# The last rsqrt ahead of the pair's output on GpSimd, and the last unit's output chain on VectorE

## The chip, the cores and the metric

The kernel runs on one core of a Trainium2 chip. The core has a matrix engine (TensorE, PE in the rows), a vector engine (VectorE, DVE), a scalar engine for activations (ScalarE, ACT), a general engine (GpSimd, POOL) and an engine that here only issues transfers (SyncE, SP). Each engine works through its own list of instructions in order; they meet through semaphores. The metric is the time of one execution on the device, in microseconds; lower is better. Where several runs are told of, the median is given.

## The reference, cut to what matters

The reference is one transformer layer with modulation: an attention block, then a mixture of four expert encoder layers, of which each batch element uses its best two. There are 16 batch elements of 256 tokens with 128 features.

```python
mod = (_silu(L0_c) @ L0_wmod).reshape(...)            # six rows for each batch element
h = _layernorm(x) * (1 + ca) + sa
x = x + ga * attn(h)                                   # 16 heads of 8 features
h = _layernorm(x) * (1 + cb) + sb
x = x + gb * sum over the two best experts e of weight[e] * encoder_layer_e(h)

# encoder_layer:
x = _layernorm(x + attention(x)) * n1w + n1b
ff = relu(x @ l1w.T + l1b) @ l2w.T + l2b               # 512 hidden features
return _layernorm(x + ff) * n2w + n2b
```

What matters below is the end of an encoder layer, `_layernorm(x + ff) * n2w + n2b`, and what follows it: times the expert's weight, summed over the two experts, times `gb`, plus `x`.

## The kernel before, in words

The work is cut into 48 units. Units 0 to 15 are the attention block of the 16 batch elements ('a'); units 16 to 47 are the 32 encoder layers ('f'), two for each batch element, which are called a pair here. A tile of a unit is 128 partitions by two halves of 128 features, since the 256 tokens are two blocks of 128.

The units are pipelined: step u computes the scores of unit u, prepares unit u+4, ends the attention of unit u-1 (`post`), runs the feed-forward part of unit u-2 (`ffn`) and writes out unit u-3 (`tail`). Each engine has its own list, written out by `walk`, which calls that engine's `body` once for each step. Most steps are in two hardware loops; the first and last ones stand written out one by one. The last steps are u = 48, 49 and 50: at u = 48 only `post` (unit 47), `ffn` (46) and `tail` (45) are left, at 49 `ffn` (47) and `tail` (46), at 50 `tail` (47) alone. So from step 49 on nothing is left beside the last unit's own chain of work, except the output of the units before it. In the encoder count v = unit - 16, so the last three are v = 29, 30 and 31; v = 28 and 29 make a pair, and v = 30 and 31 the last one.

The order within a step is the order in which `body` lists the parts. No planner moves anything at run time. On PE, ACT and DVE the slots c = 0 to 15 of `SLOTS_F` (lines 98 to 110) give each part a place in the step; on GpSimd the parts come as they stand in its `body` (from line 526).

The parts that the change and the prediction touch:

- `rsqrt(n, count)` on GpSimd (lines 530 to 539) waits for the statistics of norm n and makes `rstd` in two small operations, an addition of epsilon into `veps` (L532) and a power of -0.5 (L539). n is "r" for the first norm of an encoder layer and "f" for the second one.
- `normalise(n, ...)` on VectorE (L766 to L771) waits for that and does (x - mean) * rstd, one operation for each half (both at L770). With "r" it writes `xh2` (shown as `xh<-x,mv_r,rstd_r`), with "f" it writes `xh3`, which shares the tile `h` (shown as `h<-xh,mv_f,rstd_f`).
- In a step's list GpSimd does `rsqrt("f")`, then for the feed-forward unit `nb` (L583) and `yres` in two operations (L586, L587; shown as h2t), then `resid` for the next unit (L593), then the output of the tail unit, and last `rsqrt("r")`.
- The output of a tail unit on GpSimd is `xh3 * n2w` (L598) and `+ n2b` (L599) into `o1` (shown as z). For the first unit of a pair the product with the expert's weight follows, into `ow` (L603). For the second unit four more follow: times the weight (L606), plus `ow` (L607), times `gb` (L609), plus `x` into `y` (L612; `y` shares the tile xn). Each raises the semaphore `s_fin`; SyncE then stores `y` (L486).
- On VectorE a step begins with `x3 = ffn + yres` (L788), its statistics (L756), the first norm of the next unit at slot 3 (L770), the join of the statistics at slot 6 (L763), the last norm at slot 9 (L770), and at slot 15 the residual of the attention (L816) with its statistics and join.
- On PE the last unit's feed-forward part is two transposes (L999), hidden layer in two groups of four products (L1055), and the second layer as sixteen products (L1061), with ACT operations in between (`y1T` L676, `hid` L685).

Before, the last lines of GpSimd's list at step 48 read, cut to their order:

```python
if f.post == 'f':
    ... resid ...
if f.tail == 'f':
    pool.wait_ge(s_xh3, v + 1)
    ... the output of unit v, six operations at step 48 ...
if f.post:
    rsqrt("r", w + 1)
```

Of the kernel before, what the change touches and what calls it, by code (L numbers as in the profile page):

```python
# [38 lines left out]
P = 128  # L39
# [56 lines left out]
def due(kind, name, c):  # L96

    return kind is not None and c == {'a': SLOTS_A, 'f': SLOTS_F}[kind].get(name)
# [43 lines left out]
class Step:  # L142


    def __init__(self, u, m, t=None, k=0, phase=None):
        self.u, self.m = u, m

        def has(d):
            return phase is not None or 0 <= u + d < U

        def kind(d):
            if phase is not None:
                return phase
            return 'a' if u + d < UA else 'f'
        self.scores = kind(0) if has(0) else None
        self.maxima = has(2)
        self.maxrow = kind(1) if has(1) else None
        self.stack = kind(3) if has(3) else None
        self.prep = kind(4) if has(4) else None
        self.ahead = kind(5) if has(5) else None  # L160
        self.post = kind(-1) if has(-1) else None
        self.ffn = kind(-2) if has(-2) else None
        self.tail = kind(-3) if has(-3) else None

        if phase == 'f':
            self.pb, self.wb = 2 * t + (k + 7) // 2, 2 * t + (k + 2) // 2
            self.fb = 2 * t + (k + 1) // 2
            self.tb, self.ts = 2 * t + k // 2, k % 2
        elif phase is None:
            self.pb, self.wb = (u + 4 - UA) // 2, (u - 1 - UA) // 2  # L170
            self.fb = (u - 2 - UA) // 2
            self.tb, self.ts = (u - 3 - UA) // 2, (u - 3 - UA) % 2
        if self.prep == 'a':
            self.pb = u + 4
        self.xb = u + 5
        if self.post == 'a':
            self.wb = u - 1
        if self.ffn == 'a':
            self.fb = u - 2
        self.nqk = clip(u + 4, 0, U)  # L180
        self.nmrow = clip(u + 2, 0, U)
# [30 lines left out]
def program(nc, x_d, c_d, wmod_d, aw_d, acol_d, arow_d, wq_d, wp_d, row_d, gw_d, gb_d, out_d):  # L212
    with ExitStack() as ctx:
# [287 lines left out]
        def _(pool):  # L501
# [24 lines left out]
            def body(f):  # L526
                u, m = f.u, f.m
                p, w, z = u + 4, u - 1, u - 2

                def rsqrt(n, count):  # L530
                    pool.wait_ge(s_var[n], count)
                    ch.link(g.tensor_tensor(veps[n][:], mv[n][:, :, 1], epsc[:], ALU.add))  # L532
                    if n == "x":

                        ch.link(g.tensor_tensor(nmr[:], mv[n][:, :, 0], minus[:], ALU.mult))
                        ch.link(g.tensor_tensor(rstd[n][:], veps[n][:], halfc[:], ALU.pow))
                        g.tensor_tensor(nmr[:], nmr[:], rstd[n][:], ALU.mult).then_inc(s_rstd[n], 1)
                    else:
                        g.tensor_tensor(rstd[n][:], veps[n][:], halfc[:], ALU.pow).then_inc(s_rstd[n], 1)  # L539

                def split():

                    pool.wait_ge(s_qk, p + 1)
                    first, second, third = (parts[:, m % 2, :, i] for i in range(PARTS))
                    ch.link(g.tensor_tensor(rem[:], qk[:], first, ALU.subtract))  # L545
                    ch.link(g.tensor_tensor(second, qk[:], first, ALU.subtract))  # L546
                    g.tensor_tensor(third, rem[:], second, ALU.subtract).then_inc(s_parts, 1)  # L547

                if f.prep == 'a':
                    if isinstance(u, int):  # L550
                        for i, (lo, hi) in enumerate(MOD_ROWS):
                            if p == lo:
                                pool.wait_ge(s_mod[i], 16 * (hi - lo))
                    if isinstance(u, int) and u == -4:
                        pool.wait_ge(s_w, 80)
                    if isinstance(u, int) and u == 0:
                        pool.wait_ge(s_x[1], 16)

                    pool.wait_ge(s_xh, p + 1)
                    ge(pool, s_xn, p)  # L560
                    ch.link(g.tensor_tensor(h[:], xh[:], modrow(f.pb, CA), ALU.mult))
                    g.tensor_tensor(h[:], h[:], modrow(f.pb, SA), ALU.add).then_inc(s_h, 1)
                    rsqrt("h", p + 1)
                    pool.wait_ge(s_h, p + 1)
                if f.tail == 'f':
                    rsqrt("f", u - 2 - UA)
                if f.prep == 'f':
                    pool.wait_ge(s_xTe, f.pb + 1)
                    ge(pool, s_vp, p)
                    alone(pool)  # L570
                    g.tensor_copy(hT[:], h2T[:, bass.ds(f.pb, 1)].rearrange("p b s -> p (b s)")).then_inc(s_hTf, 1)
                if f.ffn == 'a':

                    pool.wait_ge(s_xh2, z + 1)
                    ge(pool, s_xTe, z)
                    alone(pool)
                    ch.link(g.tensor_tensor(h2t[:], xh2[:], modrow(f.fb, CB), ALU.mult))  # L577
                    alone(pool)
                    g.tensor_tensor(h2t[:], h2t[:], modrow(f.fb, SB), ALU.add).then_inc(s_h2, 1)
                if f.ffn == 'f':  # L580
                    v, r = z - UA, (m + 2) % RING

                    ch.link(g.tensor_tensor(nb[:], rows[:, r, R_N1B - 1], rows[:, r, R_L2B - 1], ALU.add))  # L583
                    pool.wait_ge(s_xh2, z + 1)
                    ge(pool, s_x3, v)
                    ch.link(g.tensor_tensor(yres[:], xh2[:], bc(rows[:, r, R_N1W - 1]), ALU.mult))  # L586
                    g.tensor_tensor(yres[:], yres[:], bc(nb[:]), ALU.add).then_inc(s_yres, 1)  # L587
                if f.post == 'f':

                    pool.wait_ge(s_wp, 32 * (w - UA + 1))  # L590
                    ge(pool, s_xh2, w)
                    alone(pool)
                    g.tensor_tensor(resid[:], at(h2, f.wb), bc(rows[:, (m + 3) % RING, R_OB - 1]), ALU.add).then_inc(s_resid, 1)  # L593
                if f.tail == 'f':
                    v, r = u - 3 - UA, (m + 1) % RING

                    pool.wait_ge(s_xh3, v + 1)
                    ch.link(g.tensor_tensor(o1[:], xh3[:], bc(rows[:, r, R_N2W - 1]), ALU.mult))  # L598
                    ch.link(g.tensor_tensor(o1[:], o1[:], bc(rows[:, r, R_N2B - 1]), ALU.add))  # L599
                    alone(pool)  # L600
                    weight = gwt[:, bass.ds(2 * f.tb + f.ts, 1)].rearrange("p (t d) -> p t d", d=1).broadcast_to([P, NT, D])
                    if f.ts == 0:
                        g.tensor_tensor(ow[:], o1[:], weight, ALU.mult).then_inc(s_fin, 1)  # L603
                        pool.wait_ge(s_fin, v + 1)
                    else:
                        ch.link(g.tensor_tensor(o1[:], o1[:], weight, ALU.mult))  # L606
                        ch.link(g.tensor_tensor(o1[:], ow[:], o1[:], ALU.add))  # L607
                        alone(pool)
                        ch.link(g.tensor_tensor(o1[:], o1[:], modrow(f.tb, GB), ALU.mult))  # L609
                        ge(pool, s_y, 16 * f.tb)  # L610
                        alone(pool)
                        g.tensor_tensor(y[:], o1[:], at(x, f.tb), ALU.add).then_inc(s_fin, 1)  # L612
                if f.prep == 'a':

                    ch.link(g.tensor_tensor(z1[:], h[:], bc(arow[:, 1]), ALU.add))
                    ch.link(g.tensor_tensor(z1[:], z1[:], modrow(f.pb, GA), ALU.mult))
                    alone(pool)
                    g.tensor_tensor(at(x, f.pb), z1[:], at(x, f.pb), ALU.add).then_inc(s_z, 1)
                if f.ahead == 'a':
                    rsqrt("x", p + 2)  # L620
                if f.prep:
                    split()
                if f.post:
                    rsqrt("r", w + 1)
            def gate(n):
                if n == 1:
# [98 lines left out]
        def _(dve):  # L725
# [47 lines left out]
            def at(t, b):  # L773
                return t[:, bass.ds(b, 1)].rearrange("p b t d -> p (b t) d")

            def body(f):
                u, m = f.u, f.m
                p, w, z, q = u + 4, u - 1, u - 2, u + 1
# [2 lines left out]
                for c in range(CH):  # L781
# [69 lines left out]
                    if due(f.tail, "last norm", c):  # L851
                        ge(dve, s_fin, v)
                        normalise("f", v + 1, x3, xh3, s_xh3)
                    if due(f.prep, "h sums", c):
                        join("h", h_sums)
                    if due(f.prep, "h norm", c):
# [273 lines left out]
```

## Time and profile before

| | |
|---|---|
| time, median of 3 runs | 919.18 us (918.52 to 919.89) |
| the profiled execution's own time | 919.71 us |
| its span, first to last instruction | 917.9 us |
| mean granted TensorE clock | 0.98 |
| busy: PE, VectorE, ScalarE, GpSimd | 85%, 79%, 69%, 60% |
| the last attention product of any unit (L925) ends at | about 884 us |

The page of the profile gives busy shares of whole engines and, in 40 slices of 23 us, how busy each engine was; the last two slices hold everything that is touched here. A timeline row reads: start, busy time, engine, line, operation, output and inputs by tile names with buffer numbers left out, count of merged instructions, and in brackets the engine's idle time before it with what ended it. Two instructions merged in one row may overlap, so the row's busy time is from the first one's start to the last one's end. A row of the chain of waits is start, length and the instruction that the end of the program was waiting for at that moment.

### The profile page before, as it was taken

How to read it: one execution, taken by the hardware profiler on the slowest of the kernel's cores; microseconds unless marked ns; L12 is line 12 of the kernel's file. 1: busy time of each engine (PE TensorE's matmuls, PEld its weight loads, DVE VectorE, ACT ScalarE, POOL GpSimd, SP SyncE). 2: the span in 40 equal slices, each digit the busy share in tenths (PEclk: the TensorE clock that was granted, in tenths of full speed). 3: DMA queues.
4: the chain of work that ended last, by engine and by line, in shares of the span. 5: the costliest groups of instructions: out<-in, count | busy, mean ns of one | idle time of the engine just before them, and what ended most of it. 6: DMA issues, size and time to landing. Idle time of an engine off the chain costs nothing.

```text
span 917.9 us, 27218 instructions
## 1 busy us (share of the span) xinstructions
PE 782.4 (85%) x8012; PEld 432.4 (47%) x8012; DVE 729.5 (79%) x1794; ACT 636.4 (69%) x1350; POOL 550.9 (60%) x829
## 2 busy tenths in 40 slices
PE   1378788788878788799999999999999999999973
PEld 0223334344334344355556555565555555565542
DVE  3187999989878778788888888888888888899531
ACT  1214878778668668687787787787877877877750
POOL 4654667767655334446577567666666666665464
PEclk9999999999989999999999999999999999999996
DMA  6943334342343345565765765666656657654220
GB/s 191 314 125 118 97 109 123 116 127 81 116 131 103 118 121 178 147 196 167 213 201 151 211 190 171 196 185 192 187 173 211 191 154 215 192 160 145 65 74 12
DMA packets 189942, 141.55 MB, mean 154 GB/s; under 512 B 9508, under 2 KB 178596, under 8 KB 189876
## 3 DMA queue, kind: packets, MB, share of 16 engines
q1 hardware_dynamic: 187604, 139.43, 50.5%
q10 hardware_dynamic: 2272, 1.31, 0.5%
q8 instruction: 33, 0.54, 0.2%
q14 instruction: 33, 0.27, 0.1%
HBM read 99.50 MB, written 40.42 MB: 152 GB/s over the span
## 4 chain that ended last, share of the span: by engine, by line
POOL 31%; issue 27%; PE 21%; DVE 13%; POOLq 2%; DMA 2%; ACT 2%; SPq 0%; DVEq 0%; ACTq 0%
DVE nmax L824 6%; PE ps_c L925 5%; PE ps_t L951 5%; POOL parts L546 4%; POOL rem L545 4%; PE ps_m L1040 2%; POOL z L599 2%; POOL z L598 2%; POOL resid L593 2%; POOL h2t L586 2%; PE ps_f L1055 2%; POOL rstd_r L539 2%; PE ps_s L955 1%; POOL nb L583 1%; POOL z L607 1%
## 5 line engine op out<-in xcount | busy, mean ns | idle before, releaser
L824 DVE TENSOR_REDUCE nmax<-ps_s 128x2 f32<-128x512 f32 x768 | 505.0, 682 | 81.7 <-PE ps_s L955 79.1
L650 ACT ACTIVATE prob<-ps_t 128x512 f32<-128x512 f32 x768 | 431.7, 601 | 129.9 <-PE ps_t L951 117.1
L951 PE MATMUL ps_t<-qst,kst 64*128 64x256 bf16 x1536 | 269.7, 277 | 50.6 <-DVE nmax L824 43.5
L955 PE MATMUL ps_s<-kst,qst 64*128 64x256 bf16 x1536 | 276.8, 283 | 9.2 <-DVE nmax L824 5.3
L925 PE MATMUL ps_c<-prob,vx 128*32 128x256 f32 x3072 | 212.1, 394 | 0.0
L951 PEld LDWEIGHTS ps_t<-qst,kst 64*128 64x128 bf16 x1536 | 98.5, 95 | 226.9 <-DVE nmax L824 112.8
L925 PEld LDWEIGHTS ps_c<-prob,vx 128*32 128x32 f32 x3072 | 83.2, 111 | 69.3 <-issue 32.5
L955 PEld LDWEIGHTS ps_s<-kst,qst 64*128 64x128 bf16 x1536 | 97.7, 95 | 24.5 <-DVE nmax L824 14.1
L545 POOL TENSOR_TENSOR rem<-qk,parts 128x512 f32<-128x512 f32 x48 | 55.8, 1163 | 66.1 <-ACT parts L708 66.1
L1055 PE MATMUL ps_f<-y1T,wp 128*128 128x256 f32 x256 | 71.4, 403 | 4.6 <-ACT hid L685 3.3
L532 POOL TENSOR_TENSOR veps_f<-mv_f,epsc 128x2 f32<-128x2 f32 x32 | 6.2, 195 | 107.5 <-DVE mv_f L763 107.5
L1061 PE MATMUL ps_f<-wp,hid 128*128 128x128 f32 x512 | 64.3, 280 | 1.4 <-ACT hid L685 1.4
L1061 PEld LDWEIGHTS ps_f<-wp,hid 128*128 128x128 f32 x512 | 61.4, 196 | 2.3 <-ACT hid L685 2.3
L546 POOL TENSOR_TENSOR parts<-qk,parts 128x512 bf16<-128x512 f32 x48 | 55.6, 1159 | 3.8
L547 POOL TENSOR_TENSOR parts<-rem,parts 128x512 bf16<-128x512 f32 x48 | 55.5, 1156 | 3.8
L685 ACT ACTIVATE hid<-ps_f,wp 128x256 f32<-128x256 f32 x128 | 53.6, 477 | 5.4 <-PE ps_f L1055 5.4
L1055 PEld LDWEIGHTS ps_f<-y1T,wp 128*128 128x128 f32 x256 | 46.4, 193 | 15.3 <-ACT hid L685 5.4
L577 POOL TENSOR_TENSOR h2t<-xh,mod 128x256 f32<-128x256 f32 x16 | 11.8, 737 | 53.4 <-DVE xh L770 53.4
L770 DVE TENSOR_SCALAR h<-xh,mv_f,rstd_f 128x128 f32<-128x128 f32 x64 | 36.4, 608 | 6.0 <-POOL rstd_f L539 6.0
L671 ACT ACTIVATE csb<-ps_c 128x512 f32<-128x512 f32 x48 | 28.8, 599 | 11.2 <-PE ps_c L925 9.6
L690 ACT ACTIVATE hT<-ps_m,acol 128x256 f32<-128x256 f32 x16 | 9.0, 563 | 39.1 <-PE ps_m L1026 39.1
L1040 PE MATMUL ps_m<-hT,wq 128*128 128x256 f32 x128 | 36.0, 404 | 0.0
(129 smaller groups left out, 1138.3 us busy)
## 6 DMA issues: line engine op xcount, KB each, us to landing
qst<-qk_s SPq DMA_DIRECT2D x48, 512.0 KB, 4.2
kst<-qk_s SPq DMA_DIRECT2D x48, 512.0 KB, 5.4
wp<-wp_d SPq DMA_DIRECT2D x32, 579.0 KB, 3.9
qk_s<-parts SPq DMA_DIRECT2D x96, 192.0 KB, 3.3
qk_s<-parts SPq DMA_DIRECT2D x96, 128.0 KB, 3.1
rows<-row_d SPq DMA_DIRECT2D x32, 384.0 KB, 4.6
wq<-wq_d SPq DMA_DIRECT2D x32, 193.0 KB, 2.4
mod<-mod_s SPq DMA_DIRECT2D x16, 384.0 KB, 7.1
```

The source lines that it names most:

```text
L545: ch.link(g.tensor_tensor(rem[:], qk[:], first, ALU.subtract))
L546: ch.link(g.tensor_tensor(second, qk[:], first, ALU.subtract))
L547: g.tensor_tensor(third, rem[:], second, ALU.subtract).then_inc(s_parts, 1)
L650: a.activation(prob[:, c % 8], ps_t[c % 2][:], ACT.Exp, scale=SCALE).then_inc(s_exp, 1)
L685: last = a.activation(hid[:, fb], ps_f[:, j * S:(j + 1) * S], ACT.Relu, bias=wp[:, m % 2, col:col + 1])
L824: ve.tensor_reduce(nmax[:, (m if c >= LAG else m + 1) % 2, :, j], ps_s[c % 2][:].rearrange("p (t k) -> p t k", t=NT), AX.X, ALU.max, negat ...
L925: last = te.matmul(ps_c[VW * j:VW * (j + 1), g // TIERS * S:(g // TIERS + 1) * S], vx[:, m, t, VW * slot:VW * (slot + 1)], prob[:, hh % 8, ...
L951: scored = te.matmul(ps_t[c % 2][:, t * S:(t + 1) * S], kst[m][rows_o, r, t * P:(t + 1) * P], qst[m][rows_o, r], start=True, stop=True)
L955: last = te.matmul(ps_s[c % 2][:, t * S:(t + 1) * S], qst[i][rows_o, r, t * P:(t + 1) * P], kst[i][rows_o, r], start=True, stop=True)
L1040: last = te.matmul(ps_m[:, i * S:(i + 1) * S], wqk[:, i * D:(i + 1) * D], hT[:], start=True, stop=True)
L1055: last = te.matmul(ps_f[:, j * S:(j + 1) * S], wp[:, m % 2, D + fb * P:D + (fb + 1) * P], y1T[:], start=True, stop=True)
L1061: last = te.matmul(ps_f[:, t * D:(t + 1) * D], hid[:, fb, t * P:(t + 1) * P], wp[:, m % 2, D + F + fb * D:D + F + (fb + 1) * D], start=(fb ...
```

## The change

At step 48 alone, GpSimd's `rsqrt("r")` is issued ahead of the output of the tail unit and no longer behind it. At step 50 alone, GpSimd leaves the output of the last unit out, and VectorE does it right behind that unit's last norm, in five operations; the sum with the other unit's part and the product with the weight are one operation there. Nothing changes in the two loops.

```diff
@@ Step.__init__
         self.tail = kind(-3) if has(-3) else None
+        self.last = isinstance(u, int) and u == U + 2
@@ GpSimd, body
+                early = isinstance(u, int) and u == U
+                if early:
+                    rsqrt("r", w + 1)
-                if f.tail == 'f':
+                if f.tail == 'f' and not f.last:
                     v, r = u - 3 - UA, (m + 1) % RING
                     pool.wait_ge(s_xh3, v + 1)
...
-                if f.post:
+                if f.post and not early:
                     rsqrt("r", w + 1)
@@ VectorE
+            def last_output(v, r):
+                def row(a):
+                    return a.rearrange("p d -> p () d").broadcast_to([P, NT, D])
+                b = v // TOPK
+                dve.wait_ge(s_xh3, v + 1)
+                ch.link(ve.tensor_tensor(o1[:], xh3[:], row(rows[:, r, R_N2W - 1]), ALU.mult))
+                ch.link(ve.tensor_tensor(o1[:], o1[:], row(rows[:, r, R_N2B - 1]), ALU.add))
+                dve.wait_ge(s_fin, v)
+                ch.link(ve.scalar_tensor_tensor(o1[:], o1[:], gwt[:, v:v + 1], ow[:], ALU.mult, ALU.add))
+                ch.link(ve.tensor_tensor(o1[:], o1[:], row(mod[:, b, GB]), ALU.mult))
+                dve.wait_ge(s_y, 16 * b)
+                ve.tensor_tensor(y[:], o1[:], x[:, b], ALU.add).then_inc(s_fin, 1)
@@ VectorE, body
                         normalise("f", v + 1, x3, xh3, s_xh3)
+                        if f.last:
+                            last_output(v, (m + 1) % RING)
```

`ch.link` makes the next operation of the same engine wait until this one is done.

## Rows read from the trace of the kernel before

**Rows 1.** The page, granted TensorE clock in 40 slices, in tenths.

```profile
PEclk9999999999989999999999999999999999999996
```

**Rows 2.** Busy time by stretch: window, engines in the header's order, clock, DMA share, GB/s.

```profile
core 0: us, PE busy (x) PEld busy (x) DVE busy (x) ACT busy (x) POOL busy (x), PEclk, DMA share, GB/s
...
896.60:907.50 10.90, 8.25 (x26) 5.92 (x26) 1.36 (x6) 2.24 (x5) 4.76 (x8) 0.56 0.00 0
```

**Rows 3.** The chain that ended last, in order of time: start, length, what.

```profile
895.18 0.71 POOL rstd_r L539
```

**Rows 4.** Timeline of GpSimd, 882 to 918 us: start, busy, instruction, count, idle before.

```profile
882.77 0.20 POOL L532 TENSOR_TENSOR veps_r<-mv_r,epsc 128x2 f32<-128x2 f32 x1 [4.31 <-DVE mv_r L763]
...
890.10 0.72 POOL L598 TENSOR_TENSOR z<-h,rows 128x256 f32<-128x256 f32 x1
890.91 0.73 POOL L599 TENSOR_TENSOR z<-z,rows 128x256 f32<-128x256 f32 x1
891.78 0.61 POOL L606 TENSOR_TENSOR z<-z,gwt 128x256 f32<-128x256 f32 x1
...
894.91 0.20 POOL L532 TENSOR_TENSOR veps_r<-mv_r,epsc 128x2 f32<-128x2 f32 x1
...
901.46 0.61 POOL L603 TENSOR_TENSOR ow<-z,gwt 128x256 f32<-128x256 f32 x1
...
914.89 0.72 POOL L612 TENSOR_TENSOR xn<-z,x 128x256 f32<-128x256 f32 x1 [0.17 <-POOL z L609]
```

**Rows 5.** Timeline of VectorE, 882 to 918 us.

```profile
882.38 0.25 DVE L763 BATCH_NORM_AGGREGATE mv_r<-st_r 128x2 f32<-128x6 f32 x2
...
883.58 0.49 DVE L756 BATCH_NORM_STATS2 st_f<-xh 128x6 f32<-128x128 f32 x2
883.98 0.58 DVE L770 TENSOR_SCALAR xh<-x,mv_r,rstd_r 128x128 f32<-128x128 f32 x2
...
891.53 0.25 DVE L763 BATCH_NORM_AGGREGATE mv_r<-st_r 128x2 f32<-128x6 f32 x2
892.95 0.42 DVE L788 TENSOR_TENSOR xh<-ps_f,h2t 128x256 f32<-128x256 f32 x1 [1.17 <-PE ps_f L1061]
893.48 0.49 DVE L756 BATCH_NORM_STATS2 st_f<-xh 128x6 f32<-128x128 f32 x2
896.02 0.60 DVE L770 TENSOR_SCALAR xh<-x,mv_r,rstd_r 128x128 f32<-128x128 f32 x2 [2.06 <-POOL rstd_r L539]
...
897.96 1.16 DVE L770 TENSOR_SCALAR h<-xh,mv_f,rstd_f 128x128 f32<-128x128 f32 x2 [1.18 <-POOL rstd_f L539]
...
910.10 0.60 DVE L770 TENSOR_SCALAR h<-xh,mv_f,rstd_f 128x128 f32<-128x128 f32 x2 [1.25 <-POOL rstd_f L539]
```

**Rows 6.** Timeline of TensorE, 884 to 918 us.

```profile
886.25 1.13 PE L1055 MATMUL ps_f<-y1T,wp 128*128 128x256 f32 x4 [0.65 <-ACT y1T L676]
...
890.86 2.05 PE L1061 MATMUL ps_f<-wp,hid 128*128 128x128 f32 x16 [0.48 <-ACT hid L685]
896.68 0.44 PE L999 MATMUL ps_f<-ident,xh 128*128 128x128 f32 x2 [3.77 <-DVE xh L770]
897.77 1.96 PE L1055 MATMUL ps_f<-y1T,wp 128*128 128x256 f32 x4 [0.66 <-ACT y1T L676]
...
903.66 3.78 PE L1061 MATMUL ps_f<-wp,hid 128*128 128x128 f32 x16 [0.93 <-ACT hid L685]
```

**Rows 7.** Timeline of TensorE, 302 to 310 us, in the attention steps.

```profile
304.04 0.37 PE L976 MATMUL ps_m<-identb,mparts 128*32 128x128 bf16 x2 [1.56 <-DVE vx L844]
304.17 1.94 PE L925 MATMUL ps_c<-prob,vx 128*32 128x256 f32 x16
...
308.48 1.07 PE L925 MATMUL ps_c<-prob,vx 128*32 128x256 f32 x16
```

**Rows 8.** VectorE's groups by shape: instruction, count, busy us, mean ns, idle.

```profile
L871 DVE TENSOR_TENSOR x<-x 128x256 f32<-128x256 f32 x8 | 3.3, 416 | 0.0
...
L749 DVE SCALAR_TENSOR_TENSOR prob<-prob 16x256 f32<-16x256 f32 x1 | 0.4, 411 | 0.0
```

**Rows 9.** The page, a queue of instruction loads, and the slowest kind of transfer.

```profile
q8 instruction: 33, 0.54, 0.2%
...
mod<-mod_s SPq DMA_DIRECT2D x16, 384.0 KB, 7.1
```

## The prediction

> **What bounds the kernel now.** I read the page first, then its slices, the chain of waits in order of time, and the timelines of single engines over the last 35 us; then, for single prices, VectorE's groups by shape. The change touches only the three last steps, so whole-engine shares say nothing; the place to read is the end of the trace. The slices show the granted TensorE clock at 9 tenths until the last one, which shows 6 [rows 1]: there is a stage at the end in which TensorE runs on its lower level. The stretch from 896.60 to 907.50 has a clock of 0.56 [rows 2]; with levels of 1 and 0.5 that means (1 - 0.56) x 2 x 10.9 = 9.6 us at the lower one, so it fell at about 897.9 and stayed there until the feed-forward products of the last unit were done.
>
> From about 884 on the chain is serial: one engine works and the others wait. Of the last unit it runs so: residual and statistics on VectorE (done at 891.53 + 0.25 = 891.78 [rows 5]), rsqrt on GpSimd, norm on VectorE, transposes and products on TensorE until 903.66 + 3.78 = 907.44 [rows 6], x3 and its statistics, rsqrt, last norm, output on GpSimd until 914.89 + 0.72 = 915.61 [rows 4], store. The chain passes through GpSimd's rstd_r at 895.18 [rows 3], although its statistics were ready at 891.78: GpSimd began veps_r at 894.91 because it was busy with the output of the pair before, from 890.10 on [rows 4]. TensorE meanwhile stood still for 3.77 us [rows 6]. That is the first wait that the change goes for; the second is the output itself, 910.70 to 915.61, six operations one behind the other.
>
> **Part one: rsqrt first.** In the step before, where nothing stood ahead of it, veps_r began 0.14 us after the statistics (882.38 + 0.25 to 882.77 [rows 4, 5]). So now it begins at 891.78 + 0.14 = 891.92. rstd_r follows 0.27 later (894.91 to 895.18 [rows 3, 4]) and takes 0.71: done at 892.90 instead of 895.89, 2.99 earlier.
>
> Not all of that arrives. VectorE's list has x3 of unit 30 and its statistics ahead of this norm, and x3 waits for TensorE until 892.95; statistics start at 893.48 [rows 5]. In the step before the norm began 0.40 behind the statistics (883.58 to 883.98 [rows 5]). So it begins at 893.88 instead of 896.02: 2.14 earlier. That is the next late thing, and it takes 0.85 of the 2.99.
>
> And it now has company. In the rows the norm takes 0.60 and 0.58 while GpSimd rests, but 1.16 at 897.96, where GpSimd was at work [rows 5]. GpSimd's six output operations now begin at 892.90 and lie where the norm is: by the spacings of 890.10, 890.91 and 891.78 [rows 4] L599 is at 893.71 and L606 at 894.58 to 895.19. The first half of the norm starts inside L599, the second comes up when L606 is about to start. I take the second as held until L606 ends, so the norm is done at 895.19 and not 893.88 + 0.60 = 894.48; before, it was done at 896.62. Gain 1.43; the ends are 2.14 (not held at all) and -1.1 (held until the whole chain is through, 892.90 + 4.81 = 897.71, from 890.10 to 894.91 [rows 4]). I lean on the row at 897.96, the nearest one: its pair lost 0.56 in all, less than one operation of GpSimd, not a whole chain.
>
> The Trainium skill (SBUF — State Buffer, "Who interferes with whom") says that VectorE and GpSimd share a port pair, and whichever issues first holds it for its whole instruction. By that rule the second half, if it issues in the gap between L599 and L606, goes first, and about 0.7 us more is gained; it is the second rival below.
>
> What GpSimd does later for this: the pair's output ends 2.8 us later (897.71 against 894.91), its store with it, which nothing waits for until the last output about 14 us later. GpSimd's next rsqrt, of unit 30, started at 896.86 after an idle stretch; now it follows at 897.71, and nb, yres and the other unit's output follow it, some 0.85 us later in all: ow is done at 901.46 + 0.61 + 0.85 = 902.92 [rows 4]. yres lies ahead of ow in the list and is needed by x3 of the last unit, behind TensorE's end at about 906; ow is needed later still. So this cover is 3 us wide at least; were it gone, every microsecond would be on the path. The moved rsqrt issues no DMA, and SyncE's queue is passed by nothing.
>
> TensorE's part then starts at 895.25 instead of 896.68. On the lower clock it lasts as long as before: x3 at about 906.0.
>
> **What the clock does.** The first group of hidden products would now run from 896.34 to about 897.47. On the higher level such a group takes 1.13 against 1.96 [rows 6]. If the clock falls at 897.9 again, the group gains 0.83; if it falls before 896.3, nothing. I take 0.4, the middle, and keep both ends.
>
> **Part two: the output on VectorE.** Five operations of 128x256. The nearest rows are L871, two inputs in SBUF, same shape, 416 ns, and the one scalar_tensor_tensor of 256 columns, 411 ns [rows 8]; a wait of VectorE on itself costs 892.95 + 0.42 to 893.48 = 0.11 [rows 5]. So 5 x (0.42 + 0.11) = 2.65, and y is done at 910.10 + 0.60 + 2.65 = 913.35 instead of 915.61: 2.26 less. GpSimd has nothing left then, so no operation is held up. Bounds: a half as in the norm, 0.30, for each gives 2.05 and a gain of 2.86; GpSimd's own price, 0.72 [rows 4], for each gives 4.15 and a gain of 0.76. I take 0.42 since shape and engine are the same. The store behind it is unchanged.
>
> **Sum.** 1.43 + 0.4 + 2.26 = 4.09 against the profiled execution's own 919.71: 915.6. That execution lies 0.53 above the median of the three runs, 919.18; the forecast is for a median, so 919.18 - 4.09 = 915.1.
>
> **The rivals.**
>
> *The clock does not fall.* TensorE's pause shrinks from 3.77 to 895.25 - 892.91 = 2.34 us. Then the two groups of L1055 cost 1.13 and L1061 2.05 instead of 3.78 [rows 6]: 2 x 0.83 + 1.73 = 3.39 in place of 0.4, so 912.1. Against it: in the attention steps a pause of 1.56 was enough, the products behind it took 1.94, and the same sixteen 1.07 four microseconds later [rows 7]. The Trainium skill (TensorE: Matmul & The Clock Gate, "HAM oscillation — how this bites in real kernels") holds that short pauses keep the clock and long ones lose it, which alone would speak for this rival. Chance 0.07.
>
> *The norm is not held.* Gain 2.14 instead of 1.43: 914.4. For it: the two engines' operations leave gaps. Chance 0.10.
>
> *VectorE's chain is dear*, at GpSimd's 0.72 an operation: 1.43 + 0.4 + 0.76 = 2.59, so 916.6. Against it: both rows of 256 columns. Chance 0.04.
>
> *The norm is held through the whole output chain*, until 897.71: TensorE starts 1.1 later than before, all of it on the lower clock, 1.1 - 2.26 = -1.2: 918.0, no change that can be measured. For it: six operations stand close together. Against: at 897.96 the pair lost 0.56 in all. Chance 0.09.
>
> *VectorE waits for its code*: slower. The place is between the last norm and the first of the five operations, code that VectorE's list did not have and reaches once. Instructions are loaded by transfers during the run [rows 9]. The dearest kind of transfer lands after 7.1 us [rows 9]; that price gives 915.1 + 7.1 = 922.2. It decides once the code comes more than 4.1 us late. Against it: VectorE has nothing to do from 899.12 until TensorE's end at 907.44, longer than any landing [rows 5, 6, 9]. Chance 0.04.
>
> **How the numbers follow.** The forecast has 0.66. A measurement of this kernel can tell about 0.2% from no change, 1.84 us: faster means under 917.3. Forecast, clock, norm and dear chain are faster: 0.66 + 0.07 + 0.10 + 0.04 = 0.87; the norm held through is the same, 0.09; code is slower, 0.04. The three runs spread by 1.37, so 915.1 alone is 914.3 to 915.9; with the clock's ends, 0 and 0.83, 913.9 to 916.3. The range adds the norm not held below (913.7) and the dear chain above (916.6) with a little of that spread: 913.4 to 917.0. The held norm, the code and the full clock stay out, 0.20.
>
> **What would show it.** In the profile after: rstd_r before L598 on GpSimd, done near 892.9 by this trace's clock; the norm behind the statistics and longer than 0.60; TensorE's pause near 2.3 us; the clock of the stretch behind it between 0.5 and 0.6; five VectorE operations of about 0.42 and no GpSimd work after the last rsqrt; last norm to store 2.7 us. The prediction is wrong if the pause is not shorter than 3 us, if the last sixteen products take about 2 us, if yres or ow end behind TensorE, or if the five operations take over 3.5 us.

## The result and the profile after

The changed kernel took 911.6 us in the median of its 7 executions (909.95 to 916.73), the kernel before 919.18 beside it (918.4 to 921.46): a ratio of 0.9926, 95% interval 0.9905 to 0.9947, or 6.8 us less (4.9 to 8.7). Two later sets of the same kernel gave 913.14 and 913.77; over all 19 executions the median is 913.2. The forecast was 915.1 with a range of 913.4 to 917.0: the sign is right, the size is not.

The last slice of the page's row of the granted clock shows 7 instead of 6 [rows 1]:

```profile
PEclk9999999999999999899999999999999999999997
```

In the chain of waits, in order of time, the rsqrt of the last unit [rows 3] is gone; the norm hangs on its own engine:

```profile
890.65 0.28 DVE st_f L760
890.93 0.06 DVE xh L774
...
891.69 0.45 PE ps_f L1020 x2
```

Now the norm that GpSimd's rsqrt releases. GpSimd's timeline of the changed kernel, 882 to 910 us (lines of the changed file: L533 and L540 are the rsqrt, L602 to L616 the pair's output):

```profile
888.83 0.20 POOL L533 TENSOR_TENSOR veps_r<-mv_r,epsc 128x2 f32<-128x2 f32 x1 [1.72 <-DVE mv_r L767]
889.10 0.70 POOL L540 TENSOR_TENSOR rstd_r<-veps_r,halfc 128x2 f32<-128x2 f32 x1
889.77 0.72 POOL L602 TENSOR_TENSOR z<-h,rows 128x256 f32<-128x256 f32 x1
890.57 0.72 POOL L603 TENSOR_TENSOR z<-z,rows 128x256 f32<-128x256 f32 x1
891.43 0.67 POOL L610 TENSOR_TENSOR z<-z,gwt 128x256 f32<-128x256 f32 x1
...
899.25 0.61 POOL L607 TENSOR_TENSOR ow<-z,gwt 128x256 f32<-128x256 f32 x1
```

and VectorE's over the same stretch:

```profile
888.50 0.25 DVE L767 BATCH_NORM_AGGREGATE mv_r<-st_r 128x2 f32<-128x6 f32 x2
889.92 0.42 DVE L807 TENSOR_TENSOR xh<-ps_f,h2t 128x256 f32<-128x256 f32 x1 [1.17 <-PE ps_f L1082]
890.45 0.49 DVE L760 BATCH_NORM_STATS2 st_f<-xh 128x6 f32<-128x128 f32 x2
890.85 0.78 DVE L774 TENSOR_SCALAR xh<-x,mv_r,rstd_r 128x128 f32<-128x128 f32 x2
...
901.66 0.42 DVE L807 TENSOR_TENSOR xh<-ps_f,h2t 128x256 f32<-128x256 f32 x1 [4.76 <-PE ps_f L1082]
...
904.28 0.60 DVE L774 TENSOR_SCALAR h<-xh,mv_f,rstd_f 128x128 f32<-128x128 f32 x2 [1.25 <-POOL rstd_f L540]
904.91 0.42 DVE L787 TENSOR_TENSOR z<-h,rows 128x256 f32<-128x256 f32 x1
905.37 0.42 DVE L788 TENSOR_TENSOR z<-z,rows 128x256 f32<-128x256 f32 x1
905.83 0.48 DVE L790 SCALAR_TENSOR_TENSOR z<-z,gwt,ow 128x256 f32<-128x256 f32 x1
906.35 0.42 DVE L791 TENSOR_TENSOR z<-z,mod 128x256 f32<-128x256 f32 x1
906.81 0.43 DVE L793 TENSOR_TENSOR xn<-z,x 128x256 f32<-128x256 f32 x1
```

The rsqrt now waits for its statistics alone, and the idle time in brackets ended with them. The norm follows its own engine's statistics by 0.40 and takes 0.78, where [rows 5] had 0.60 without company and 1.16 with it. Its row merges two halves. VectorE's timeline over 890.8 to 890.9 and over 891.4 to 891.6 shows each by itself:

```profile
890.85 0.53 DVE L774 TENSOR_SCALAR xh<-x,mv_r,rstd_r 128x128 f32<-128x128 f32 x1
891.30 0.33 DVE L774 TENSOR_SCALAR xh<-x,mv_r,rstd_r 128x128 f32<-128x128 f32 x1
```

The first half was slowed while GpSimd's second output operation ran (until 891.29); the second half began right behind that operation and took 0.33. From the last norm's end, 904.88, to the end of `y`, 907.24, are 2.36 us; before, GpSimd needed 4.91 for it [rows 4, 5].

TensorE's timeline of the changed kernel, 884 to 910 us:

```profile
887.83 2.05 PE L1082 MATMUL ps_f<-wp,hid 128*128 128x128 f32 x16 [0.48 <-ACT hid L689]
891.69 0.44 PE L1020 MATMUL ps_f<-ident,xh 128*128 128x128 f32 x2 [1.81 <-DVE xh L774]
892.78 1.13 PE L1076 MATMUL ps_f<-y1T,wp 128*128 128x256 f32 x4 [0.65 <-ACT y1T L680]
894.84 2.08 PE L1076 MATMUL ps_f<-y1T,wp 128*128 128x256 f32 x4 [0.93 <-ACT hid L689]
897.85 3.78 PE L1082 MATMUL ps_f<-wp,hid 128*128 128x128 f32 x16 [0.93 <-ACT hid L689]
```

The pause is 1.81 us instead of 3.77 [rows 6]. The first group of hidden products took 1.13 and so ran on the higher level of the clock (2.4 GHz), the second took 2.08 and ran on the lower one (1.2 GHz).

**The sum by the trace.** From x3 of unit 30 to the end of the span (unrounded 917.86 and 909.48): before 917.86 - 892.95 = 24.91 us [rows 5], after 909.48 - 889.92 = 19.56. Of these 5.35 us the shorter pause gives 1.96, the first hidden group 1.96 - 1.13 = 0.83, the output 4.91 - 2.36 = 2.55. But the two profiled executions lie 919.71 - 911.6 = 8.1 apart, their spans 8.38: x3 of unit 30 itself came 3.03 us earlier, at a place that no changed line has reached. That is the first thing that the runs had to explain.

### The profile page after: what moved, and what is told of

Read it like the earlier page. It is cut to its first block, busy times and chain, and to the rows that moved or that the text cites. A ratio compares the mean times of both kernels' runs of the same rounds, so it can differ in the third digit from the quotient of the medians.

```text
span 909.5 us, 27216 instructions
## 1 busy us (share of the span) xinstructions
PE 777.7 (86%) x8012; PEld 430.4 (47%) x8012; DVE 731.8 (80%) x1799; ACT 636.5 (70%) x1350; POOL 546.5 (60%) x823
## 4 chain that ended last, share of the span: by engine, by line
POOL 31%; issue 28%; PE 20%; DVE 13%; POOLq 3%; DMA 2%; ACT 2%; SPq 0%; DVEq 0%; ACTq 0%
DVE nmax L843 6%; PE ps_c L946 5%; PE ps_t L972 5%; POOL parts L547 4%; POOL rem L546 4%; PE ps_m L1061 2%; PE ps_f L1076 2%; POOL resid L594 2%; POOL z L603 2%; POOL h2t L587 2%; POOL z L602 2%; POOL rstd_r L540 2%; PE ps_s L976 1%; PE ps_f L1082 1%; POOL nb L584 1%
## 5 line engine op out<-in xcount | busy, mean ns | idle before, releaser
L533 POOL TENSOR_TENSOR veps_f<-mv_f,epsc 128x2 f32<-128x2 f32 x32 | 6.2, 195 | 103.0 <-DVE mv_f L767 103.0
```

## The experiments

Theory A: the changed lines give what the tail shows, and the rest of the profiled difference is the state of the clock ahead of it. Theory B: those 3.0 us belong to the change as well.

### The kernel before once more (null)

No edit.

> The kernel before, unchanged. Its trace and the one shown differ, if at all, only in where TensorE's granted clock falls. Theory A (the tail of the change gives 5.3 us in the profiled pair, and the other 3.0 us are falls of the clock in the attention steps between 200 and 390 us, which come and go from run to run): time 918 to 921, ratio 1.000 within 0.002, and this trace has another set of falls before 390 us than the five of the first trace, with starts of the late steps that move by one to three us. Theory B (those 3.0 us belong to the change): time 918 to 921, and the same five falls at the same places, 201, 235, 263, 304 and 382 us.

Measured: 918.78 against 919.59, ratio 0.9992 (0.9979 to 1.0004). Its profiled execution had 916.42, with x3 of unit 30 at 889.70:

```profile
889.70 0.42 DVE L788 TENSOR_TENSOR xh<-ps_f,h2t 128x256 f32<-128x256 f32 x1 [1.17 <-PE ps_f L1061]
```

That is 3.25 us earlier than 892.95 [rows 5], in the same program. Busy time by stretch shows where; the columns are those of [rows 2], and the last three are TensorE's granted clock, the DMA share and GB/s. First the shown execution of the kernel before:

```profile
232.00:242.00 10.00, 8.49 (x80) 3.97 (x76) 8.28 (x23) 6.11 (x14) 4.94 (x10) 0.83 0.45 140
258.00:272.00 14.00, 9.52 (x87) 4.64 (x80) 9.16 (x31) 7.40 (x18) 6.61 (x9) 0.76 0.25 75
300.00:310.00 10.00, 7.55 (x77) 3.56 (x76) 6.77 (x16) 4.88 (x11) 2.30 (x5) 0.83 0.46 140
```

and then the second one:

```profile
232.00:242.00 10.00, 9.12 (x96) 4.54 (x94) 9.65 (x26) 8.57 (x20) 6.97 (x12) 1.00 0.37 107
258.00:272.00 14.00, 9.49 (x92) 4.45 (x94) 10.20 (x36) 7.43 (x17) 5.50 (x8) 0.88 0.39 114
300.00:310.00 10.00, 8.02 (x96) 4.13 (x96) 6.72 (x14) 6.79 (x15) 1.47 (x2) 1.00 0.49 143
```

Two falls of the clock are missing and one is shorter; a fall between 374 and 390 us is longer (0.79 there instead of 0.89). The changed kernel's own trace has the second pattern (1.00, 0.88, 1.00 and 0.79). From x3 of unit 30 to the end the second execution took 24.87 us, as the first one's 24.91. So the 3.0 us are a matter of the execution, not of the change. Over all traces, of this run and of those below, x3 of unit 30 came between 889.7 and 894.2. It goes with the time that TensorE spent on the lower clock after 100 us: in the four traces with about 14 us of it (null, the changed kernel's first one, no_gap, warm_before) x3 came at 889.7 to 890.4, in the nine with 20 to 24 us at 891.8 to 894.2. Kernels with and without the change stand in both groups.

### Each half alone (rsqrt_only, output_only)

```diff
# rsqrt_only: the last output goes back to GpSimd
-                if f.tail == 'f' and not f.last:
+                if f.tail == 'f':
-                        if f.last:
-                            last_output(v, (m + 1) % RING)
# output_only: the rsqrt goes back behind the pair's output
-                early = isinstance(u, int) and u == U
+                early = False
```

> Only the first half of the change: rsqrt of the last unit ahead of the pair's output; the last output stays on GpSimd. Theory A: the norm's end moves by about 2.0 us and the clock gives between 0 and 3.4 us more, so 914 to 917.2. Theory B: the 3.0 us come with this half or the other: 911 to 914 if with this one. In the trace TensorE's pause before the last transposes is 1.8 to 2.3 us.

> Only the second half: the last unit's output on VectorE in five operations; rsqrt stays behind the pair's output on GpSimd. Theory A: 2.4 us less than before and nothing else, 916.5 to 917.0, with TensorE's pause still 3.8 us and the last products still on the lower clock (3.8 us for the sixteen of the second layer). Theory B: 913.5 to 914 if the 3.0 us come with this half.

Measured: the rsqrt alone 915.66, ratio 0.9958 (0.9940 to 0.9977), 3.9 us less; the output alone 916.76, ratio 0.9973 (0.9954 to 0.9992), 2.5 us less. The tails by trace, from x3 of unit 30 to the end: 22.14, so 2.77 less (pause 1.96 shorter, first hidden group 0.83), and 22.74, so 2.17 less. With the output alone the clock fell ahead of the transposes, which cost 0.38 of the 2.55. The halves add up: 3.9 + 2.5 = 6.4 against 6.8 and less for the whole.

### The whole change again (again, again2)

No edit.

> The whole change once more. Theory A: 909.9 to 916.7, a median of 912 to 914, and a trace in which the clock falls at other moments of the tail than the first one, so that one, two or none of the three groups of products of the last unit run on the higher level. Theory B: the median again at 911.6 and the same falls as in the first trace.

> The whole change a third time, for one more trace of its tail. Theory A: from x3 of unit 30 to the end 16.9 to 20.4 us, depending on where the clock falls; the median between 911.6 and 913.6.

Measured: 913.14, ratio 0.9926 (0.9910 to 0.9943), and 913.77, ratio 0.9943 (0.9924 to 0.9962); the median of again2 is 0.2 above what was expected. The tails were 20.28 and 20.14 us, so 4.63 and 4.77 less than before. They differ from the first trace in one row alone, the first hidden group. TensorE's timeline of the third execution:

```profile
893.53 0.44 PE L1020 MATMUL ps_f<-ident,xh 128*128 128x128 f32 x2 [1.80 <-DVE xh L774]
894.62 1.71 PE L1076 MATMUL ps_f<-y1T,wp 128*128 128x256 f32 x4 [0.66 <-ACT y1T L680]
897.26 2.08 PE L1076 MATMUL ps_f<-y1T,wp 128*128 128x256 f32 x4 [0.93 <-ACT hid L689]
```

With the same pause of 1.80 the clock fell within that group (1.71 us; 1.85 in the second execution, 1.13 in the first).

### The clock held (warm_before, warm_after, held_before, held_after)

The edits, cut to the added calls:

```diff
+            def warm(n):
+                for _ in range(n):
+                    te.matmul(ps_s[0][:, 0:D], ident[:], ident[:], start=True, stop=True)
@@ step 49 alone, ahead of the waits for: xh2, y1T, the first hidden half, the second one
+                            warm(26)   # warm_before; 11 in warm_after, 15 in held_before, 7 in held_after
+                            warm(3), warm(5), warm(5)
```

> The kernel before, with idle-time products added on TensorE in step 49 alone: 26 small products of the identity with itself into a PSUM bank that nothing reads any more, ahead of the wait for the last transposes, and 3, 5 and 5 more in the pauses of the last unit's feed-forward part. Their results are not used. Theory A (the last unit's products run at the clock that the pause leaves, and the order of the work is otherwise as told): the granted clock stays at full until the last products are done, the two groups of hidden products take 1.13 each and the sixteen 2.05 instead of 1.96, 2.07 and 3.78, and the time is 3.3 us under that of before, 916. Theory C (the clock of the tail hardly matters, or the added products stand in the way): 919 or more.

> The changed kernel with the same added products, 11, 3, 5 and 5 of them. Theory A: a tail on the full clock from x3 of unit 30 to the end of 16.9 us, against 19.6 and 20.3 in the two traces of the changed kernel; time 910 to 911, some 2.5 us less than the changed kernel's, and 5 us under the kernel before with its own added products: 2.0 of the norm, 2.4 of the output, and nothing of the clock. Theory D (the changed kernel already has the full clock in most executions, and its traces show the rarer case): no gain over the changed kernel's 911.6 to 913.1.

Measured: 916.84, ratio 0.9976 (0.9960 to 0.9991), and 909.62, ratio 0.9903 (0.9883 to 0.9923). The clock stayed up, but the added products of the first form ran past the norm's end, by 1.9 us in the kernel before (transposes at 895.80 by its own trace, the norm done at 893.86) and by 0.5 in the changed one. So both were cut and timed again.

> The kernel before with the idle-time products cut to what fits the pause: 15, 3, 5 and 5, results unused. In the first form the 26 ran 1.9 us past the norm's end. Theory A (the tail's length is the sum of its steps, the clock included): from x3 of unit 30 to the end 21.3 us, and 3.5 us under the kernel before: 915.7. Theory E (the time depends on something ahead of the last steps, which differs from execution to execution, more than on the tail): the stretch up to x3 of unit 30 differs by some us from trace to trace and the difference of the medians from 3.5 by as much.

> The changed kernel with 7, 3, 5 and 5 such products. Theory A: 16.8 us from x3 of unit 30 to the end, 4.5 us less than the kernel before with its products (2.0 of the norm, 2.5 of the output), so about 911. If what the change gains beyond its traced tail, about 1.5 us, comes from executions whose last products had the full clock, the difference between the two kernels with products is 4.5 and no more; if it comes from elsewhere, it is 6 or more.

TensorE's timeline of held_after (each added product shows as two instructions, so the 7 are x14):

```profile
892.48 1.73 PE L985 MATMUL ps_s<-ident 128*128 128x128 f32 x14
894.46 0.44 PE L1027 MATMUL ps_f<-ident,xh 128*128 128x128 f32 x2 [0.25 <-DVE xh L774]
...
895.56 1.13 PE L1085 MATMUL ps_f<-y1T,wp 128*128 128x256 f32 x4
...
897.64 1.11 PE L1085 MATMUL ps_f<-y1T,wp 128*128 128x256 f32 x4
...
899.70 2.03 PE L1093 MATMUL ps_f<-wp,hid 128*128 128x128 f32 x16
```

All three groups ran at the full clock, and the tail was 16.91 us; with the kernel before it was 21.41. So without the clock's part the change is worth 4.50 us by trace, 1.95 of the norm and 2.55 of the output. The times: 915.0, ratio 0.9962 (0.9947 to 0.9976), and 911.53, ratio 0.9921 (0.9900 to 0.9942), which is 3.5 us apart by the medians and 0.41% or 3.8 us by the ratios. That agrees with 4.5 within the intervals, about 2 us each way. The medians scatter by about as much: held_after's tail is 0.4 us shorter than warm_after's and its median 1.9 longer.

### The norm without company, and the gap that lets it through (clear_norm, no_gap)

```diff
# clear_norm
                 if early:
                     rsqrt("r", w + 1)
+                    pool.wait_ge(s_xh2, w + 1)
# no_gap
                     ch.link(g.tensor_tensor(o1[:], o1[:], bc(rows[:, r, R_N2B - 1]), ALU.add))
-                    alone(pool)
+                    if not early:
+                        alone(pool)
```

> The changed kernel with one more wait on GpSimd: the pair's output begins only when the norm of the last unit is done, so the norm has no company. Theory A, from the trace of the changed kernel, in which the norm took 0.78: it takes 0.60, TensorE's pause is 0.2 us shorter, ow ends 1.5 to 2 us later and still ahead of x3; the time moves by 0.2 us, not to be told from the changed kernel. The prediction's reading (the second half held through an operation of GpSimd) would have 0.7 us.

> The changed kernel, with the empty instruction ahead of the third output operation of the pair left out in step 48, so that this operation follows the second one by about 0.08 us instead of 0.14. Theory A (what let the second half of the norm through was the 0.14 us between two GpSimd operations): the second half is held until the third operation is done, the norm takes 1.2 to 1.5 instead of 0.78, TensorE's pause is 2.4 to 2.5 and the time about 0.6 us more. Rival (the norm is held by no more than the operation that its first half meets, whatever the gap): 0.78 and a pause of 1.8 again.

Measured: clear_norm 913.59, ratio 0.9943 (0.9925 to 0.9962). Its norm and, on TensorE, the transposes behind it:

```profile
893.30 0.58 DVE L775 TENSOR_SCALAR xh<-x,mv_r,rstd_r 128x128 f32<-128x128 f32 x2
893.94 0.44 PE L1021 MATMUL ps_f<-ident,xh 128*128 128x128 f32 x2 [1.61 <-DVE xh L775]
```

The norm took 0.58 and the pause was 1.61, so company costs 0.2 us in the changed kernel and no more. In no_gap (915.27, ratio 0.9950, 0.9931 to 0.9968) the two timelines read, GpSimd first:

```profile
891.05 0.72 POOL L603 TENSOR_TENSOR z<-z,rows 128x256 f32<-128x256 f32 x1
891.85 0.61 POOL L611 TENSOR_TENSOR z<-z,gwt 128x256 f32<-128x256 f32 x1
```

```profile
891.33 1.21 DVE L775 TENSOR_SCALAR xh<-x,mv_r,rstd_r 128x128 f32<-128x128 f32 x2
```

and the two halves of that norm, from VectorE's timeline over 891.3 to 891.4 and over 892.0 to 892.3:

```profile
891.33 0.52 DVE L775 TENSOR_SCALAR xh<-x,mv_r,rstd_r 128x128 f32<-128x128 f32 x1
891.77 0.77 DVE L775 TENSOR_SCALAR xh<-x,mv_r,rstd_r 128x128 f32<-128x128 f32 x1
```

GpSimd's second operation ended at 891.77, its third began 0.08 later and lasted 0.61 as usual, and the norm ended at 892.54, just behind the third. The first half took 0.52, as in the changed kernel (0.53); the second one began right behind GpSimd's second operation there too, but took 0.77 instead of 0.33. In the changed kernel the gap was 0.14 (891.29 to 891.43): the norm ended at 891.63, in the middle of the third operation, and it was that one which took 0.67. So in these traces the norm's second half goes first or waits for a whole operation according to 0.06 us of gap; the pause is 2.23 in one (2.4 to 2.5 was expected) and 1.81 in the other. A gap of about 0.14 gave a norm of 0.77 to 0.79 in each of the seven other traces that have it; the gap of 0.08 was traced once. The timing agrees in sign, but its interval overlaps the changed kernel's.

### A version with all that helped (warm_all, best, best2)

The gate is the stage that chooses the two experts, eight batch elements at a time, so it runs twice, near 260 and near 378 us; the traces show falls of the clock around both. The edits are cut to the added calls; in all three versions the gate's wait for `s_qk` also goes ahead of the one for `hsum`.

```diff
# warm_all: warm_after, and in PE's gate(n)
+                if n == 1:
+                    keep(14)            # products into an unused part of ps_m, ahead of the wait for hsum
+                pe.wait_ge(s_gtop, n + 1)
+                keep(9)                 # behind the gate's first product
# best: warm counts 6, 3, 5, 5; keep(8) and keep(4) at the second gate alone; clear_norm's wait
# best2: best without that wait
```

> The changed kernel with the added products in the last step, and with more of them in the pauses of the two gate stages: 14 ahead of the second gate's first product and 9 in each stage while the weights are worked out on VectorE. Theory A (falls of the clock around the gates, at 262 and 378 us in every trace so far, cost about 1 us each): 1 to 2 us less than with the last step's products alone, 908.5 to 910. Rival: the falls come from the attention steps around the gates and stay, or the added products delay the gate: the same time or up to 2 us more.

> The changed kernel with all that helped: products in the last step (6, 3, 5 and 5), the pair's output on GpSimd behind the norm, and 8 and 4 products in the pauses of the second gate stage. Theory A: 16.6 us from x3 of unit 30 to the end, no fall of the clock at 378, 1 us less than the changed kernel with products alone: 908 to 909.5. Rival: falls elsewhere take it back: 909.5 to 911.

> The version with products in the last step and around the second gate, without the wait that put the pair's output behind the norm: with that wait x3 came 0.65 us behind TensorE's end and the last output 0.7 us late. Theory A: 16.9 us from x3 of unit 30 to the end instead of 18.0, and a time of 908.5 to 910.5, under the changed kernel's 913.2 and the kernel before's 919. Rival (the gate's products cost as much as they save): 911 to 912, as with the last step's products alone.

Measured: 909.36, ratio 0.9908 (0.9887 to 0.9929); 909.99, ratio 0.9905 (0.9880 to 0.9930); 911.13, ratio 0.9901 (0.9879 to 0.9923). All are faster than the kernel before. Against the changed kernel (0.9926, 0.9926 and 0.9943) the ratios are lower by 0.2 to 0.4%, with intervals that overlap, so the step beyond it rests on the traces: tails of 17.32, 18.03 and 16.89 us instead of 19.6 to 20.3. That step is the last step's products. The gate's products are not shown to gain time: warm_all has 909.36 against warm_after's 909.62, and best2 911.13 against held_after's 911.53. best and best2 both came out in the range of their rivals and not of theory A. From 374 to 392 us the granted clock was 1.00 in warm_all and best, but 0.91 in best2 with the same 8 and 4 products as in best, and 0.91 in held_after without any. In warm_all the 9 products of the first gate ran from 259.17 on for 3.74 us, since the clock had fallen at 258.9, which delays that gate; best and best2 leave them out.

That best's tail is longer than best2's is the cover of the prediction at its end. VectorE's timeline of best:

```profile
899.54 0.42 DVE L808 TENSOR_TENSOR xh<-ps_f,h2t 128x256 f32<-128x256 f32 x1 [0.81 <-POOL h2t L588]
...
902.88 0.60 DVE L775 TENSOR_SCALAR h<-xh,mv_f,rstd_f 128x128 f32<-128x128 f32 x2 [1.97 <-POOL rstd_f L540]
```

x3 waits for GpSimd's yres and no longer for TensorE, and the last norm waits 1.97 for its rsqrt instead of 1.25, since GpSimd still makes ow: on the full clock TensorE is done 8.84 us after x3 of unit 30 instead of 11.71, and the wait had put GpSimd's output 1.75 us later. The two delays, 0.65 and 0.72, are more than the 0.2 that the clear norm gave.

## Why the prediction was wrong

**The rsqrt and the norm's start: as forecast.** Forecast 0.14 from statistics to rsqrt and 0.40 from x3's statistics to the norm; measured 0.08 and 0.40. It was seen that x3 on VectorE would take 0.85 of the 2.99 us.

**The hold of the norm: the step that failed.** The second half was to wait for the third output operation, and the gain to be 1.43; it was 1.96. The forecast went by the row at 897.96, where the operations of GpSimd follow each other by 0.08 to 0.09. GpSimd's timeline of the kernel before:

```profile
897.78 0.45 POOL L583 TENSOR_TENSOR nb<-rows 128x128 f32<-128x128 f32 x1
898.31 0.72 POOL L586 TENSOR_TENSOR h2t<-xh,rows 128x256 f32<-128x256 f32 x1
899.12 0.72 POOL L587 TENSOR_TENSOR h2t<-h2t,nb 128x256 f32<-128x256 f32 x1
```

Ahead of the third output operation the gap is 0.14, which the prediction had in its own rows (890.91 + 0.73 to 891.78 [rows 4]) and did not compare. no_gap shows that the gap decides. The Trainium skill (SBUF — State Buffer, "Who interferes with whom") says that whichever of the two engines issues first has the shared port pair for its whole instruction and the other is blocked, where VectorE's operation runs in a mode that uses both of its ports. The order in the trace agrees with that (second half done at 891.63, third operation 0.67 instead of 0.61); that this norm runs in such a mode no run here shows. The forecast had set this rule behind the row. The rival in which the norm is not held at all was nearer with its 2.14; the measured case lies between, because the first half did wait, for the second operation.

**The output: right in kind, too dear.** Forecast 2.65, measured 2.36. The operations took 0.42 as forecast, and 0.48 for the one with a scalar for each partition. The link was mis-sized: 0.11 was read from x3 to its statistics, where an empty instruction stands in between; in the new chain, which has none, one operation begins 0.04 behind the other. Gain 2.55 and not 2.26.

**The clock: within its ends.** Forecast 0.4 between 0 and 0.83; the three traces of the changed kernel show 0.83, 0.11 and 0.25. It fell each time, behind a pause of 1.80 and shorter ones of 0.65 and 0.93; in the first trace it fell only behind the first hidden group. The runs that held the clock filled all of these pauses, so they do not tell which of them loses it. The Trainium skill (TensorE: Matmul & The Clock Gate, "HAM oscillation — how this bites in real kernels") puts the loss of the clock down to long idle gaps between products. With no pause longer than 1.81 us, about half of that before, the clock fell all the same, so here the trace does not agree. The rival's 912.1 (912.0, had its sum taken the second hidden group at its own 2.07 and not at the first one's 1.96) is close to the first median by number only: no trace of the changed kernel shows its mechanism.

**What was hidden: as forecast.** ow ended at 899.86 and x3 began at 901.66; the last norm waited 1.25 for its rsqrt, as before [rows 5]. The code of the five operations was there in time (904.88 to 904.91).

**The sum and the range.** With the terms as measured the sum is 4.6 to 5.35 instead of 4.09, so 913.8 to 914.6 instead of 915.1. That lies inside the range: the hold, the output and the clock as measured do not by themselves make 911.6, and for the other 2.2 us no trace shows a cause. The two later medians, 913.14 and 913.77, lie at the lower end of the range. The range itself failed on its scatter, which it took from three runs, 1.37 us. The executions of the kernel before told of here lie between 914.65 and 923.12, and the place where the change begins moves by up to 4.5 us from trace to trace; it came later where TensorE had spent more time on the lower clock.

**What stays open.** The three ratios stand for 6.8, 6.8 and 5.2 us, the traced tails for 5.35, 4.63 and 4.77. The first and third tails lie within the intervals of their ratios (4.9 to 8.7 and 3.5 to 7.0), the second one below its own (5.2 to 8.3). So a rest of 0.5 to 2 us is not explained. With the clock held in both kernels it did not show (3.8 against 4.50). Executions in which more of the last products ran at the full clock would explain it, but none was traced. Chance in the stretch ahead would as well: it moves x3 of unit 30 by more than that, in both kernels.

## What to carry to other kernels

Where two engines share a port, compare the gap between the other engine's operations with the gap in the row that you reason from: here 0.08 and 0.14 us gave a norm of 1.21 and of 0.78. When a change sits at the end of a program, measure it from the last event that it cannot have touched, here x3 of unit 30; whole times of two executions differ by more than the change. Price a dependent chain on one engine from a link that has nothing else in it.

## What the runs showed of the hardware

A pause of TensorE of 1.80 us was followed by a fall of the clock in each of the three traces of the changed kernel, and small products in this pause and in those behind it held it: 1.13, 1.11 and 2.03 instead of 1.13 to 1.85, 2.08 and 3.78. Too many of them cost part of what they gain: warm_before's tail was 23.22 us, held_before's 21.41. VectorE's dependent operations follow one another by 0.04 us in the new chain, where no empty instruction stands between them, and by 0.11 from x3 to its statistics, where one does. A waiting half of the norm went ahead of GpSimd's next operation at a gap of 0.14 us and behind it at 0.08.
